# Two unread 0.8 MB memory-to-memory transfers during the last image of a convolution

### What is the reference?

```python
def _quant_ste(x, bits):
    n = float(2 ** (bits - 1) - 1)
    s = jnp.max(jnp.abs(x)) + 1e-12
    xq = jnp.round(x / s * n) / n * s
    return x + jax.lax.stop_gradient(xq - x)
def _qconv(x, w):                      # 3x3, padding 1, 8 bits
    ...
def _bn(x, gamma, beta):               # mean and variance over batch, height, width
    ...
identity = x
out = _qconv(x, w1)
out = _bn(out, gamma1, beta1)
out = jax.nn.relu(out)
out = _qconv(out, w2)
out = _bn(out, gamma2, beta2)
out = out + identity
return jax.nn.relu(out)
```

### What does the change do?

Two transfers are added to SyncE's program, each 128 rows of 6,272 bytes (802,816 bytes) of x, from DRAM to a new DRAM buffer that nothing reads. The first waits until 123 of the 128 chunks are combined, the second until 124 are. They use the same queue as all other transfers of SyncE. At the very end SyncE also waits for both.

```diff
+    unread = nc.dram_tensor("unread", (2, P, HW // 2), F32, kind="Internal").ap()
...
+        unread_stored = sem("unread_stored")
...
             sp.dma_start(x_held, x_own[:, TAPS * P // 2:(XE - 1) * N2]).then_inc(early_loaded, 16)
+
+            for k in range(2):
+                sp.wait_ge(combined, (B - 1) * CH - 1 + k)
+                sp.dma_start(unread[k], x_d[:, k, 0:HW // 2]).then_inc(unread_stored, 16)
             sp.wait_ge(shared_done, B * CH)
             sp.dma_start(ident, diagonal).then_inc(ident_loaded, 16)
...
             sp.wait_ge(out_stored, len(PIECES_D) * 16)
+            sp.wait_ge(unread_stored, 2 * 16)
```

### Where does the old version spend its time?

How to read it: one execution, slowest core, us unless ns; L and a number is a source line. 1 busy time by engine, 2 the same in 40 slices (tenths; PEclk the granted TensorE clock), 3 DMA queues, 4 the chain that set the end, 5 groups by cost and what they waited for, 6 DMA issues and landing times.

```text
span 591.7 us, 10888 instructions; the slowest of 8 cores (588.7 to 591.7 us)
## 1 busy us (share of the span) xinstructions
PE 397.0 (67%) x4314; PEld 303.6 (51%) x4314; DVE 507.8 (86%) x836; ACT 277.3 (47%) x382; POOL 280.8 (47%) x268
## 2 busy tenths in 40 slices
PE   0000000000599999999999999999999998898610
PEld 0000000000268878777887877788788666565400
DVE  1199998777979999999999999999999977787475
ACT  0000000000047566675757666575766476676445
POOL 4000000000069999999999999999999500000000
PEclk9999999999999999999999999999999999999965
DMA  8999999999805999999999984000000399999998
GB/s 243 336 330 343 335 345 340 341 338 339 277 1 203 244 323 329 342 317 311 328 312 323 324 304 137 1 2 1 1 2 2 59 281 330 339 340 332 339 331 303
DMA packets 18482, 148.34 MB, mean 251 GB/s; under 512 B 2176, under 2 KB 3712, under 8 KB 8064
## 3 DMA queue, kind: packets, MB, share of 16 engines
q1 hardware_dynamic: 17568, 146.26, 74.8%
q10 hardware_dynamic: 864, 1.39, 0.9%
HBM read 113.92 MB, written 33.72 MB: 250 GB/s over the span
## 4 chain that ended last, share of the span: by engine, by line
PE 58%; DMA 22%; DVE 14%; ACT 3%; issue 1%; POOL 0%; ACTq 0%; DVEq 0%
PE psum L524 22%; PE psum L476 15%; DMA ring<-x 11%; DVE ring L711 9%; PE psum L474 8%; PE psum L558 7%; DMA ring<-y_spill 7%; DMA ring<-gamma_rows 4%; PE psum L506 4%; ACT ring L649 2%; PE psum L512 2%; PE psum L456 1%; ACT q L640 1%; DVE taps_and_x L917 1%; DVE q L777 0%
## 5 line engine op out<-in xcount | busy, mean ns | idle before, releaser
L415 POOL TENSOR_TENSOR ring<-ring 128x392 f32<-128x392 f32 (+1 forms) x128 | 183.1, 1430 | 28.8 <-ACT ring L618 25.2
L591 ACT ACTIVATE q<-ring,numbers 128x1680 uint16<-128x1680 f32 (+1 forms) x62 | 106.4, 1717 | 120.0 <-DVE numbers L754 120.0
L524 PE MATMUL psum<-q,taps_and_x 128*128 128x196 f16 x1512 | 153.6, 249 | 0.1
L396 POOL TENSOR_TENSOR ring<-q 128x420 f16<-128x420 f16 (+1 forms) x65 | 59.6, 918 | 160.9 <-DVE q L777 160.9
L524 PEld LDWEIGHTS psum<-q,taps_and_x 128*128 128x128 f16 x1512 | 132.9, 96 | 0.3 <-DVE by_image L785 0.3
L792 DVE BATCH_NORM_STATS2 ring<-ring 128x6 f32<-128x392 f32 x252 | 129.2, 551 | 0.1
L785 DVE CUSTOM_DVE_ANT_1 ring<-psum,ring 128x784 f32<-128x784 f32 x128 | 122.4, 956 | 2.6 <-POOL ring L415 2.5
L711 DVE TENSOR_REDUCE ring<-ring 128x1 f32<-128x3136 f32 x29 | 97.8, 3413 | 14.7 <-DMA ring<-x 14.7
L613 ACT COPY ring<-psum 128x392 f32<-128x392 f32 x128 | 62.2, 486 | 102.5 <-PE psum L476 99.2
L456 PE MATMUL psum<-w_t 128*128 128x384 f16 x92 | 18.8, 347 | 110.8 <-DVE ring L748 110.4
L476 PE MATMUL psum<-u,taps_and_x 128*128 128x392 f16 x256 | 85.3, 333 | 0.2 <-DVE u L766 0.2
(11 more groups left out here) (105 smaller groups left out, 309.2 us busy)
## 6 DMA issues: line engine op xcount, KB each, us to landing
ring<-x SPq DMA_DIRECT2D x46, 1568.0 KB, 35.9
y_spill<-ring SPq DMA_DIRECT2D x17, 1568.0 KB, 16.5
ring<-y_spill SPq DMA_DIRECT2D x15, 1568.0 KB, 25.2
ring<-x SPq DMA_DIRECT2D x12, 392.0 KB, 24.3
ring<-x_own SPq DMA_DIRECT2D x3, 1568.0 KB, 40.2
out<-ring SPq DMA_DIRECT2D x12, 392.0 KB, 4.7
ring<-y_spill SPq DMA_DIRECT2D x2, 784.0 KB, 8.0
ring<-w ACTq DMA_DIRECT2D x2, 576.0 KB, 21.4
```

The lines of the kernel that those rows point to most:

```text
L415: nc.gpsimd.tensor_tensor(here[:, 0:2 * rows].rearrange("p (r k) n -> p r k n", k=2), here[:, 2:4].rearrange("p (r k) n -> p r k n", r=1). ...
L524: mm = pe.matmul(bank, w1_t[:, ODD_ROW * row + 5 * k + weight, :], rows(c, row + 2 * k)[:, :, AT_COL[at_col]:AT_COL[at_col] + W2], start=( ...
L591: nc.scalar.activation(pixels(p, lo, hi), pixels_in(p, lo, hi), ACT.Identity, bias=v("raised"), scale=v("x_steps")).then_inc(q_ready, 1)
```

### What were the times without the change?

| what | value |
|---|---|
| median of the runs | 596.62 us |
| time of the profiled execution | 593.48 us |
| its span, slowest core (core 3) | 591.7 us |
| spans of the eight cores | 588.7 to 591.7 us |
| granted PE clock, mean by core | 0.975 to 0.979 |
| PE busy | 397.0 us (67%) |
| DVE (VectorE) busy | 507.8 us (86%) |
| ACT (ScalarE) busy | 277.3 us (47%) |
| POOL (GpSimd) busy | 280.8 us (47%) |
| queue q1, all transfers of SyncE | 146.26 MB |

### What happened to the run time?

About level: a run takes 0.18% more time than it did.

With the two copies the kernel takes 598.68 us against 597.53 us for the kernel before in the same set of runs: ratio 1.0018, 95% interval 1.0009 to 1.0026, so it is slower by about 1.1 us, a change within 0.2%. One of the 17 executions of the changed kernel, 641.71 us with a lower clock on four cores, was in the chip's slower state and is left out of the ratio.

What follows compares the result with a forecast made beforehand. PE and VectorE bound the stretch of the copies, the queue's last y_spill load the end; 2.0 us of push-back less 0.5 for gaps gave 596.6 + 1.5 = 598.1; predicted 598.0 us, range 596.0 to 600.0.

Steps and rivals of the forecast that it cites:

- Where it acts: DMA queue, idle between 460 and 465 us: copies between DRAM buffers touch nothing that PE and VectorE use there.
- The rate of a copy: Copies in the queue: if read and write share about 331 GB/s, their 3.21 MB take 9.7 us.
- the full rate: Rival, nearly equally likely: copies take 4.9 us in all, queue empty by 465.5 us, time stays at 596.6 us.
- When the queue is free: Copies begun near 460.5 us end near 470.2; the diagonal, issued at 467.20, lands near 471.5, still in time.
- The 4.3 us of delay that it could bear: Diagonal landed at 469.0 us, its matmul starts at 473.33, so 4.3 us of delay are free.
- What a shift of the stream costs: y_spill loads: what is still queued at 468 us moves the last landing and the end almost one for one; 2.0 us pushed back.
- the band above: Whole kernel: slower by over 0.2%, chance 0.49; within 0.2% had 0.44, faster by over 0.2% had 0.07.
- the sum: End of kernel: 2.0 us of pushed-back stream less about 0.5 us for gaps is 1.5 us; 596.6 + 1.5 = 598.1.
- the 0.5 us allowed for gaps of the stream: y_spill stream, 0.84 busy in 476 to 478 us: its gaps take about 0.5 us off the 2.0 us push-back.

Runs made afterwards that it cites:

- four traces without a backlog: One trace of the kernel before, two with the copies released two images earlier (ratios 1.0009, 1.0004), one with stores from the ring instead (1.0003).

### Why was the prediction right?

**Where it acts.** It was said that the copies cost the engines nothing and that the only thing to ask is when the queue is free again. That holds: the first convolution lasts 297.5 to 297.6 us with and without them, and only what stands behind them in the queue changed, the diagonal (the 64 KB identity matrix) landing 4.66 us after its issue in the mean of the cores against 1.77. The Trainium skill, in "DMA: Bandwidth & Descriptors", section on queues, rings and completion order, says that descriptors of a queue are consumed in ring order on each DMA engine; by that rule, what is behind the copies is taken up after them, and the trace agrees with these two landing times.

**The rate of a copy.** It was bounded by letting read and write share the 331 GB/s that the busy queue shows, 9.7 us for both copies, against 4.9 us at the full rate. The rate that came of it was right: with four copies in place of two the queue moved 157 to 168 GB/s of payload over 8 us of one core's trace. The same payload stored from the on-chip ring, half the DRAM traffic, landed in 3.3 to 3.9 us a piece where a copy took 5.5 to 11.2, and left the diagonal at 2.08 us.

The reason given for the rate, that reading and writing share one limit, is not shown: the stores moved 401 to 439 GB/s in the full windows of 1 us of every core, so 331 GB/s is no limit for writes, and a copy did not always run at half of it. In the five traces in which copies stand ahead of the diagonal, take the cores two by two (0 and 1, 2 and 3, 4 and 5, 6 and 7). In all 20 pairs the core whose copies are issued first by its own clock reached 351 to 420 GB/s of payload in a window of 1 us early in its copies, and the other 157 to 301. So the slow rate fits two cores that copy at the same time. The clocks of the cores are not aligned, so this is a pattern and no proof. The Trainium skill, "HBM Reference", section on the specifications of TRN2, gives about 358 GB/s to each of two cores that share a memory; if reads and writes draw on that one share, a copy would move some 179 GB/s, an estimate from that page. The measured 157 to 168 lie a little under it, and the 401 to 439 GB/s of the stores lie above the page's share; here the measurement decides.

**When the queue is free.** The end of the copies was put about 3 us behind the issue of the diagonal, and the diagonal's landing at 4.3 us behind it. The copies were done 4.0 us behind it in the mean (4.2 on core 3), about 1 us later than thought, and on core 3 the diagonal landed 4.8 us behind its issue (3.5 to 5.4 us over the cores). The 4.3 us of delay that it could bear held, but barely: in a second trace of the same kernel one core's diagonal took 6.2 us, 4.4 us more than before, and its matmul waited 0.2 us. With four copies it took 15.1 us and did set the time, at plus 10.5 us.

**What a shift of the stream costs.** It was said to be almost one for one, and that was the step that gave the sign. With the copies put behind the diagonal, where nothing of them is hidden, the first half-image loads landed 8.4 us later on core 3 and the kernel took 601.34 us against 593.05, plus 8.3 us. For the small shift of the change it held less well. On one chip, the change against the same copies two images earlier, the first y_spill load behind the diagonal landed 2.4 us later, the sixth to tenth 0.4 to 0.9 us later and the last one 1.2 us later.

**The size.** The forecast of 598.0 us was plus 1.4 us on a kernel before of 596.6 us, which took 597.53 us in the larger set; measured are plus 1.1 us (1.0018) in the large set of runs and plus 0.2 to 0.4 us (1.0007, with 1 inside the interval) on another chip. By its chances the forecast leaned to the band above: slower by more than 0.2% had 0.49, and the measured 0.18% lies in the band within 0.2%, which had 0.44. That the number comes so near is partly luck, as terms were off in both directions. The copies ended 1 us later than the sum had them, which adds. Over the first loads the delay shrinks by more than the 0.5 us allowed for gaps of the stream, on core 3 from 3.0 us at the diagonal to 2.5 us four transfers later and 1.3 us at the first half-image loads. Later it grows again: the mean delay against the kernel before is 0.4 to 0.8 us at the sixth to tenth load and 2.4 us at the last. Why it grows again is open.

The sum was made for one core, while the time is that of the slowest. In the mean over the cores the last stage is 103.0 us with the copies (103.69 and 102.22) and 101.2 us in four traces without a backlog (101.10, 101.64, 100.65, 101.27), plus 1.8 us; its longest core is 104.0 us (104.56, 103.53) against 103.5 us (102.94, 104.28, 102.74, 104.02), plus 0.5 us. With the copies the cores lie closer together. Why the cores with the shorter stages lose more than the others was not tried; each kernel has one trace here, two at most, so this split is a reading and not a proof.

**The main cause.** The kernel is slower by 0.18% because two memory-to-memory copies, at some 160 GB/s of payload, are not done when the diagonal and the loads of the second convolution enter the same queue, and the last stage is bound by that queue: its last load lands 93.4 and 91.9 us behind the issue of the diagonal in the two traces of the change and 90.7 to 91.0 us in the four without a backlog. The mechanism is shown by these landings and by the two larger doses, plus 8.3 us with nothing of the copies hidden and plus 10.5 us with four copies. That it makes up the whole 0.18% is not shown. The same copies two images earlier give 1.0009 and 1.0004, the same payload stored from the ring at the same moment 1.0003, and both bring the diagonal back to about 2 us. What stays open: the mean of these three is 1.0005, so up to about 0.3 us might belong to the new buffer or the wait at the end, and the intervals don't part it from zero; and the change and the early copies differ by only 0.0003 on the one chip on which both ran.

### What carries over to other kernels?

An idle stretch of the queue is free only up to its end: ask when the added transfer is done, with a memory-to-memory copy counted at twice its bytes when all cores copy together, as here, and what stands behind it. If the next stage is bound by the queue, as by its last loads here, what is left over is paid: most of it when it is 8 to 10 us, between half and all of it when it is 2 us. Nineteen microseconds earlier the same copies are hidden. A small transfer behind a large one (64 KB of the diagonal) had 4 us of slack in the kernel before, a little over 1 us in the mean with two copies ahead of it, and nearly 10 us of waiting with four.

### What did the runs show that I had not expected?

With four copies in place of two PE had nothing to do from 472 to 480 us on core 0, and its granted clock fell from 1.00 to 0.67 and then 0.50 of full speed, that is to the 1.2 GHz level, and was back at 1.00 (2.4 GHz) in the window that starts at 485 us. Stores from the ring to DRAM ran at 411 GB/s in a window of 2 us on core 3, above the 331 to 340 GB/s that the loads of the kernel before reach there in the windows of 10 us from 490 to 550 us. And the copies of the change ran at 336 GB/s of payload on core 3 from 462 to 464 us before they fell to 157: a burst at twice the expected rate. Core 2, whose copies were issued 1.06 us later by its own clock, shows no such burst in its first full 2 us of copying:

```profile
463.00:465.00 2.00, 2.00 (x20) 1.57 (x18) 2.00 (x4) 0.71 (x2) 1.75 (x2) 1.00 0.95 226
```

Whether the queue of the neighbouring core, still idle, gave core 3 the room was not tried. The 20 pairs of cores above all fit it.
